# Casting weights from DRAM to DRAM with access patterns that do not merge

## The diff under test

Each cast gets an access pattern whose outer loop runs over halves of the rows (or over the rows and then the two heads), so that neighbouring rows no longer merge into one long run. A DMA still writes the same 1 MB and reads the same 2 MB; a packet writes 4096 B where it wrote 32768 B. The order in which the rows are copied changes, too.

```diff
+    def halves(rows):
+
+        return rows.rearrange("p (k x) -> k p x", k=2)
+
     def cast(n):
         if n < 22:
             if n >= 2:
                 E.wait_ge(S[f"cd{n % 2}"], 16 * (n // 2))
-            E.dma_start(d["dwc"].ap()[n], d["dw"].ap()[n]).then_inc(S[f"cd{n % 2}"], 16)
+            E.dma_start(halves(d["dwc"].ap()[n]), halves(d["dw"].ap()[n])).then_inc(S[f"cd{n % 2}"], 16)
         elif n < 30:
             k = n - 22
-            E.dma_start(d["woc"].ap()[2 * k:2 * k + 2], d["wo"].ap()[2 * k:2 * k + 2]).then_inc(S["cw"], 16)
+            E.dma_start(d["woc"].ap()[2 * k:2 * k + 2].rearrange("h p o -> p h o"),
+                        d["wo"].ap()[2 * k:2 * k + 2].rearrange("h p o -> p h o")).then_inc(S["cw"], 16)
         else:
             k = n - 30
-            E.dma_start(d["guc"].ap()[k], d["gu"].ap()[k]).then_inc(S["cg" if k < 44 - K.late else "cl"], 16)
+            E.dma_start(halves(d["guc"].ap()[k]), halves(d["gu"].ap()[k])).then_inc(S["cg" if k < 44 - K.late else "cl"], 16)
```

## What the kernel has to compute

```python
# x: (4, 4096, 2048) float32
q, k, v = (norm(x) @ W for W in (Wq, Wk, Wv))      # 16 heads of 128
scores = einsum('bthd,bshd->bhts', q, k) * tril(ones)
attn = softmax(scores / T ** 0.5)
x = x + norm(einsum('bhts,bshd->bthd', attn, v) @ Wo)
g = (norm(x) @ gate_w.T) * gate_s                   # gate_w: (5632, 2048)
u = (norm(x) @ up_w.T) * up_s
x = x + norm(((silu(g) * u) @ down_w.T) * down_s)
```

## Baseline

| what | value |
|---|---|
| median of the runs | 3541.05 us |
| span of the profiled execution on its slowest core (core 1), which is its time | 3530.8 us |
| spans of the odd cores 1, 3, 5, 7 | 3530.8, 3526.2, 3515.6, 3513.6 us |
| spans of the even cores 0, 2, 4, 6 | 3431.7, 3431.1, 3438.0, 3435.3 us |
| busy share of TensorE, VectorE, ScalarE, GpSimd | 96%, 58%, 38%, 10% |
| TensorE busy from 200 to 900 us | 679.05 us |
| granted clock of TensorE, core 1 | 0.986 |
| DMA of core 1: packets, bytes | 237698, 578.23 MB |
| GpSimd's busy time for one issue of a cast / of a load of wq | 510 ns / 557 ns |
| first and last issue of a cast | 365.2 us, 2144.7 us |

### Profiler output for the unedited kernel

The page is one execution under the profiler, slowest core; times in us unless marked ns, Lnnn a source line. Parts: engine busy times, 40 slices in busy tenths (PEclk is TensorE's granted clock), DMA queues, the critical chain, the costliest instruction groups (busy, mean ns, idle before and its releaser), DMA issues.

```text
span 3530.8 us, 53448 instructions; the slowest of 8 cores (3431.1 to 3530.8 us)
## 1 busy us (share of the span) xinstructions
PE 3394.3 (96%) x17692; PEld 1684.0 (48%) x17692; DVE 2043.6 (58%) x2701; ACT 1324.0 (38%) x1734; POOL 357.0 (10%) x673
## 2 busy tenths in 40 slices
PE   6999999989989999999989989999999999999997
PEld 3444444544445555555544445666444444444443
DVE  3332006868768888887785566666444444433446
ACT  3333116756657777777772221111000222111001
POOL 1100001111111111111111121111000000000002
PEclk9999999999999999999999999999999999999998
DMA  7433514778668676668644468666678767554557
GB/s 207 142 124 102 117 38 63 137 131 141 127 126 148 139 150 150 142 121 101 79 167 176 166 210 268 239 234 237 223 227 238 214 207 221 158 155 148 154 153 272
DMA packets 237698, 578.23 MB, mean 164 GB/s; under 512 B 109744, under 2 KB 126128, under 8 KB 211120
## 3 DMA queue, kind: packets, MB, share of 16 engines
q1 hardware_dynamic: 197152, 409.03, 37.0%
q0 software_dynamic: 21840, 148.91, 23.3%
q10 hardware_dynamic: 18432, 16.79, 1.4%
HBM read 544.26 MB, written 210.76 MB: 214 GB/s over the span
## 4 chain that ended last, share of the span: by engine, by line
PE 85%; DMA 5%; DVE 4%; issue 2%; ACT 2%; POOL 1%; SPq 0%; DVEq 0%; ACTq 0%; POOLq 0%
PE ps L766 26%; PE ps L598 16%; PE ps L548 12%; PE ps L819 12%; PE ps L636 7%; PE ps L616 7%; PE ps L711 4%; DVE acc L923 1%; DMA sdw<-vh 1%; DMA xs<-x 1%; DMA vh<-dwc 1%; PE ps L513 1%; DMA dw<-dwc 1%; DMA vh<-vscr 1%; DVE st L858 1%
## 5 line engine op out<-in xcount | busy, mean ns | idle before, releaser
L1393 ACT ACTIVATE P<-ps 128x1024 bf16<-128x1024 f32 (+2 forms) x752 | 738.7, 985 | 389.0 <-PE ps L616 286.4
L923 DVE TENSOR_TENSOR acc<-acc,P 128x1024 f32<-128x1024 f32 (+4 forms) x752 | 744.2, 990 | 80.1 <-ACT P L1393 10.0
L598 PE MATMUL ps<-xT_o,wr_o 128*128 128x512 bf16 (+1 forms) x3072 | 751.2, 371 | 2.3 <-ACT kh L1384 0.4
L766 PE MATMUL ps<-z,gw 128*128 128x512 bf16 x2464 | 533.8, 380 | 3.1 <-DVE tmp L1127 3.1
L616 PE MATMUL ps<-qh_o,kh 128*128 128x512 bf16 (+1 forms) x1760 | 435.2, 341 | 27.0 <-ACT P L1393 26.4
L548 PE MATMUL ps<-wv,xT_o 128*128 128x512 bf16 x2048 | 450.4, 381 | 7.5 <-DMA wv<-wv 7.5
L598 PEld LDWEIGHTS ps<-xT_o,wr_o 128*128 128x128 bf16 x3072 | 298.4, 98 | 313.1 <-issue 14.1
L636 PE MATMUL ps<-P,vh 128*128 128x512 bf16 (+1 forms) x1760 | 434.9, 341 | 9.1 <-POOL P L1608 8.6
L766 PEld LDWEIGHTS ps<-z,gw 128*128 128x128 bf16 x2464 | 241.4, 98 | 295.4 <-issue 5.8
L548 PEld LDWEIGHTS ps<-wv,xT_o 128*128 128x128 bf16 x2048 | 199.7, 98 | 244.2 <-issue 11.6
L819 PE MATMUL ps<-dw,F 128*128 128x512 bf16 x1232 | 267.2, 379 | 0.0
(11 more groups left out here) (126 smaller groups left out, 2544.4 us busy)
## 6 DMA issues: line engine op xcount, KB each, us to landing
guc<-gu POOLq DMA_DIRECT2D x44, 1024.0 KB, 12.3
gr<-guc SPq DMA_DIRECT2D x44, 1024.0 KB, 7.9
gw<-sgu SPq DMA_DIRECT2D x88, 512.0 KB, 4.3
dw<-sdw SPq DMA_DIRECT2D x80, 512.0 KB, 4.8
sgu<-gs POOLq DMA_DIRECT2D x66, 512.0 KB, 5.9
gw<-guc SPq DMA_DIRECT2D x66, 512.0 KB, 4.8
xs<-x SPq DMA_DIRECT2D x30, 1024.0 KB, 5.7
dw<-dwc SPq DMA_DIRECT2D x60, 512.0 KB, 4.8
```

What stands on the lines that cost most here:

```text
L598: t = E.matmul(c.ps[:, b:b + w], c.wr[odd][n % 3][:, i * 128:(i + 1) * 128], xT[:, i, src:src + w], start=i == 0, stop=i == 15)
L766: t = E.matmul(c.ps[:, bk:bk + w].rearrange("p (t c) -> p t c", c=128), wt[:, gu * 1024 + k * 128:gu * 1024 + (k + 1) * 128], zf[:, k], st ...
L923: E.tensor_tensor(c.acc[:, dst:dst + w], c.acc[:, dst:dst + w], P[:, src:src + w], op=ALU.add).then_inc(S["zs"], 1)
L1393: E.activation(c.P[g % 6][:, 0:nc], c.ps[:, b:b + nc], AF.Exp, scale=1.0 / 64.0).then_inc(S["edone"], 1)
```

## On the chip

New time over old: 1.1049, so slower.

The changed kernel takes 3908.2 us (3908.21 and 3908.55 us) against 3541 us: 1.1049 times as long, 95% interval 1.1026 to 1.1072. Both kernels have runs that were disturbed, which the ratio leaves out. The odd cores' spans are 3899 to 3906 us, the even cores' 3869 to 3883 us, on average 382 and 442 us more than before. The slowest core is now core 3; it is an odd core like core 1 before, with the same program.

What follows compares the result with a forecast made beforehand. The prediction took TensorE to bound the kernel where the casts run, so longer casts cost nothing; only the traffic beside them counted, minus 4 us: 3541 - 4 = 3537 us, range 3515 to 3560 us.

Steps and rivals of the forecast that it cites:

- What bounds the kernel: From about 365 to 2145 us TensorE bounds the kernel; it idles 68 us from 200 to 2500 us, mostly not through DMA.
- The pace of the casts: At the pace of wq's load a cast lands in 16.6 instead of 11.7 us, 363 us more over 74 casts.
- Nobody waits for it: The longer landing of casts costs nothing: each is read hundreds of microseconds after writing, and casts are issued 24 us apart.
- The traffic beside the casts: Loads from dwc, with 43 us of waits on VectorE and TensorE, get in sooner between shorter packets: minus 4 us.
- the strongest case against me: Smaller packets slow all attention-stage loads, unit loads' wait triples, TensorE idles: plus 75 us, 3616 us; slower by over 2%: 0.03.
- The small gain: Shorter packets let other loads in sooner, slightly outweighing the delay from longer casts: minus 4 us over the kernel.
- GpSimd's issue: On GpSimd, 10% busy, issuing a cast may grow from 0.51 to some 0.6 us, 7 us in all.

## Looking back

### Why the prediction was wrong

**What bounds the kernel: right for the kernel before, and of no help.** I said that TensorE bounds it, with 68 us idle between 200 and 2500 us. That says how little a change can bring there, not how much it can cost.

**The pace of the casts: the step that failed.** I took the pace of a cast in pieces of 4096 B from the load of wq, whose pieces have that size: 16.6 us. The casts of dwc took 50.3 us, with two under way at a time, where they had taken 13.2 us. Those of guc took 26.5 us by their median, which is too short because their counts mix in one semaphore; 128 packets of 0.32 us one after another make some 41 us, an estimate from a stretch with one cast alone. With 16 steps outermost the casts of dwc took 14.8 us, so the pace itself was no bad figure for a cast on all engines. I had looked at the size of the pieces only. The load of wq runs over 128 rows outermost; the changed casts of dwc and guc run over 2. With 2 outermost, all data of a cast goes to 2 of the 16 DMA engines. **This is the main cause of the measured outcome:** with an outermost loop of 16 and the very same 4096 B packets the kernel took 3509 us, with a loop of 2 and packets of 32768 B it took 4117 us, and with loops of 4 and 8 it took 3645 and 3521 us, where the change took 3908 us. The view used here does not name the engine of a packet; their number is read from the share of the DMA engines, 12.1% or 1.9 of 16 while one cast was alone on its queue, and from the packets of 4 bytes, of which each cast had 14 x 128, 12 x 64, 8 x 32 and none with loops of 2, 4, 8 and 16, and 14 x 16 with the long packets. The Trainium skill, in "DMA: Bandwidth & Descriptors", section "Why a DMA increments its semaphore by 16 and not by 1", states that the number of engines is the largest up to 16 that divides the slowest dimension of both access patterns. By that rule the change had to be read as a change from 16 engines to 2, and all five counts agree with it.

**"Nobody waits for it": wrong in two ways.** First, unchanged loads share the crowded engines, and a load spread over all 16 has landed only when its slowest part has; that V's late part was on just these engines is inferred, as no view names them. The load of a head's V took 36.9 us for 9.4 us, the store ahead of it on the same queue 11.6 for 6.2 us. TensorE waited 256.1 us for V, before 7.9 us. Second, GpSimd waits, before it issues a cast of dwc, for the one two back; at 50 us per cast it waited 283 us in all, with the masks of the attention behind it in its stream, and TensorE waited 82.2 us for these masks, before 8.6 us. The wait stands in the code ahead of the cast, and I had read only who *reads* the cast. Together with 48 us of longer busy time at a lower clock this is 370 of 375.5 us. Changing only the casts of guc cost 208 us, mostly by way of V (TensorE waited 174.9 us for it, before 7.9 us); changing only those of dwc cost 162 us, by V (85.6 us) and by GpSimd (81.8 us, before 8.6 us) about alike.

**The traffic beside the casts: the right place, the wrong size and sign.** I gave it minus 4 us, a tenth of 43 us of waits for loads of dwc, and in the strongest case against me plus 75 us. It was plus 248 us of waits for V alone, a load that TensorE had hardly waited for and so was missing from my 43 us; the waits that I did price did not grow: 18.1 us for VectorE's unit loads (before 32.8) and 9.3 us for TensorE's later ones (before 10.5). A wait of 7.9 us says that a load comes nearly in time; it does not say how much later it may come.

**The small gain: there, but hidden.** Spread over 16 engines, packets of 4096 B were 0.9905 times the time before (0.9862 to 0.9949). In the profiles TensorE is idle 117 us in place of 137 us; its wait for P from ScalarE is 13.6 for 26.4 us. My reason for it, that shorter packets let other loads in sooner, is not borne out by the landings: V's load took 9.9 us (before 9.4), a unit load 8.5 us (8.2). VectorE's wait for unit loads did fall, from 32.8 to 18.8 us. The order of the rows differs too, and the cause of the per cent stays open.

**GpSimd's issue.** I expected 0.6 us. It was 1.08 us with a loop of 2 and 0.575 us with one of 16, on an engine that is 10% busy. With runs of 32768 B and a loop of 2 it was 0.61 us, beside the largest loss of all; so it decided nothing.

The range of 3515 to 3560 us was narrow because I priced the change by the one property that its description names.

### What to carry to other kernels

When an access pattern changes, read its outermost size before the size of its runs: a copy whose slowest loop has 2 steps ran on 2 of 16 DMA engines here, and cost 10% of a kernel that TensorE bounds. In the profile the sign of it was a cast landing almost four times as late (50.3 for 13.2 us) while the DMA's busy share *fell*, with thousands of new packets of 4 bytes. If short packets are wanted, a pattern with 16 steps outermost gives them at no loss.

Look also for waits in the issuing engine's own stream: a slow DMA that is read late can still stop what stands behind its issue.

### What the runs showed of the hardware

- A DMA issued from GpSimd on c of 16 engines leaves (16 - c) times n packets of 4 bytes, where n is the number of runs per engine: 1792, 768, 256 and 0 per cast with c = 2, 4, 8 and 16. They seem to cost issue time: 1081, 848, 681 and 575 ns. But they are not all of it: a cast of woc in 256 pieces, without any, took 700 ns.
- The landing of a 1 MB cast of dwc with c = 2, 4, 8 and 16: 50.3, 28.0, 19.0 and 14.8 us. V's load, not changed itself, lands in 36.9, 20.9, 10.7 and 9.9 us. From 8 to 16 engines V's load has little left to gain.
- A landing time is to be read with the semaphore: where several DMAs under way at once count on one, as those of guc do, the view gave 7.0 to 51.2 us for casts of one size; where they do not, as for dwc, 44.6 to 66.8 us.
- With casts on two engines each, long packets made the slower kernel: 4117 us with 32768 B, 3908 us with 4096 B. They held up the store of the units' sums, but not V's load (32.9 for 36.9 us). The Trainium skill, in "DMA: Bandwidth & Descriptors", section "Queues, rings and completion order", states that an engine takes turns between its queues packet by packet. The longer store of the units' sums, 24.1 for 11.6 us, agrees with that.
